# The convolution's products ahead of the expert's second layer in TensorE's slot order

### Which function is being tuned?

```python
xn = ln_c(x)                                   # over channels
off = conv3x3(xn, offset_kernel) + offset_bias # 27 values a pixel: 18 offsets, 9 masks
# for each pixel and tap: four corners gathered at the shifted place, weighted, times sigmoid(mask)
bil = einsum("bhwkg,bhwkgc->bhwkc", w, samples) * mask
x = x + bil.reshape(..., 9 * 256) @ kernel + bias
t = x;  n = ln_t(t)
probs = softmax(n @ router_w.T);  rw, re = top_k(probs, 2);  rw /= rw.sum()
y = n + sum(rw[e] * (gelu(n @ w1[e] + b1[e]) @ w2[e] + b2[e]) for e in re)
out = t + y
```

### What does the change do?

In each slot, the call that makes the convolution's products moves from behind the tile's second layer (L1002) and the turn of the next tile (L1016) to ahead of both. What stands before them in the slot (the router's turns and logits, the sorting's two products) and behind them (the turn of the corner sums, the first layer) stays.

```diff
                     pe.matmul(dst, ones[:], total, start=False, stop=True).then_inc(placed, 1)
+                if 0 <= (q := slot - LAG) < SLOTS:
+                    conv(q)
                 if (i := TILE_AT.get(slot - L2)) is not None:
                     pe.wait_ge(gelu, 2 * KC * (i + 1))
...
                     ins.then_inc(x_tr, 1)
-                if 0 <= (q := slot - LAG) < SLOTS:
-                    conv(q)
                 if 0 <= (q := slot - TURN_LAG) < SLOTS:
                     pe.wait_ge(stt, 6 * q + 6)
```

### Where does the old version spend its time?

One profiled execution on the slowest core, in us unless ns is written; L12 is line 12 of the kernel. 1 busy time (PEld: TensorE's weight loads), 2 busy tenths in 40 slices (PEclk: granted clock), 3 DMA queues, 4 the chain that ended last, 5 costly groups with the idle time before them and its releaser, 6 DMA issues.

```text
span 2500.0 us, 48980 instructions
## 1 busy us (share of the span) xinstructions
PE 2301.5 (92%) x14358; PEld 2058.6 (82%) x14358; DVE 1968.1 (79%) x5904; ACT 1549.1 (62%) x3744; POOL 1691.1 (68%) x1703
## 2 busy tenths in 40 slices
PE   7799998978999999999999999999999998999795
PEld 6788888856898888889888987888878887888695
DVE  4789999867797789779987889778977988776243
ACT  4565555535666676667666676667666766666374
POOL 1657665776557777777777777777777777765445
PEclk9899999989999999999999999999999999999997
DMA  9999999989999999999999999999999999995465
GB/s 308 358 384 399 402 400 374 343 338 355 371 346 353 380 383 369 355 361 388 380 353 358 389 375 343 352 381 378 365 353 366 386 375 344 354 368 188 159 206 178
DMA packets 367330, 869.88 MB, mean 348 GB/s; under 512 B 49176, under 2 KB 178456, under 8 KB 366496
## 3 DMA queue, kind: packets, MB, share of 16 engines
q0 software_dynamic: 190464, 671.20, 71.8%
q1 hardware_dynamic: 175344, 193.96, 22.7%
q10 hardware_dynamic: 1264, 1.59, 0.2%
HBM read 729.67 MB, written 142.16 MB: 349 GB/s over the span
## 4 chain that ended last, share of the span: by engine, by line
PE 32%; DVE 29%; DMA 16%; POOL 11%; issue 7%; ACT 4%; ACTq 1%; SPq 0%; DVEq 0%; POOLq 0%
DMA arena<-corner_table,plan_st 12%; PE psum L969 12%; DVE arena L888 10%; DVE psum L888 8%; POOL arena L461 8%; PE psum L1057 6%; PE psum L1013 6%; PE psum L1041 3%; POOL usort L479 3%; DMA xin<-usort 2%; DVE acc L849 1%; PE psum L1031 1%; PE psum L1010 1%; PE psum L938 1%; DMA yg<-ysort,pos 1%
## 5 line engine op out<-in xcount | busy, mean ns | idle before, releaser
L461 POOL DMA_INDIRECT arena<-corner_table,plan_st x1152 | 1147.0, 996 | 504.7 <-issue 241.6
L969 PE MATMUL psum<-wc_sb,bt 128*128 128x256 f32 x4608 | 1106.3, 383 | 18.7 <-ACT bt L566 18.7
L969 PEld LDWEIGHTS psum<-wc_sb,bt 128*128 128x128 f32 x4608 | 847.5, 192 | 118.7 <-ACT bt L566 20.7
L888 DVE SCALAR_TENSOR_TENSOR psum<-arena,plan_st,psum 128x256 f32<-128x256 f32 x1788 | 742.2, 482 | 235.0 <-ACT psum L561 231.5
L561 ACT ACTIVATE psum<-arena,plan_st 128x256 f32<-128x256 f32 x894 | 402.3, 475 | 224.8 <-DMA arena<-corner_table,plan_st 177.2
L566 ACT ACTIVATE bt<-psum 128x512 f32<-128x512 f32 x576 | 339.3, 589 | 230.5 <-PE psum L1041 227.9
L1041 PE MATMUL psum<-ident,arena 128*128 128x128 f32 x2304 | 353.1, 276 | 61.8 <-DVE arena L888 45.7
L1041 PEld LDWEIGHTS psum<-ident,arena 128*128 128x128 f32 x2304 | 282.1, 142 | 147.1 <-DVE arena L888 77.6
L888 DVE SCALAR_TENSOR_TENSOR arena<-arena,plan_st,psum 128x256 f32<-128x256 f32 x894 | 386.5, 473 | 0.0
L888 DVE SCALAR_TENSOR_TENSOR arena<-arena,plan_st 128x256 f32<-128x256 f32 x774 | 315.5, 477 | 65.2 <-ACT arena L561 64.2
L493 POOL DMA_INDIRECT yg<-ysort,pos x256 | 248.8, 972 | 137.7 <-issue 74.4
(11 more groups left out here) (112 smaller groups left out, 1942.5 us busy)
## 6 DMA issues: line engine op xcount, KB each, us to landing
xin<-usort SPq DMA_DIRECT2D x164, 256.0 KB
ysort<-tile_buf SPq DMA_DIRECT2D x164, 256.0 KB, 5.4
arena<-in_x SPq DMA_DIRECT2D x64, 512.0 KB, 12.2
corner_table<-arena SPq DMA_DIRECT2D x128, 256.0 KB, 9.8
arena<-corner_table,plan_st POOLq DMA_INDIRECT x1152, 7.1
out<-acc SPq DMA_DIRECT2D x128, 128.0 KB
usort<-xin SPq DMA_DIRECT2D x20, 256.0 KB
usort<-zeros SPq DMA_DIRECT2D x20, 256.0 KB, 7.7
```

The lines of the kernel that those rows point to most:

```text
L461: pool.indirect_dma_start(ring[r], None, tables[s // BLOCKS], bass.IndirectOffsetOnAxis(ap=plan_st[:, v // HU, CORNERS, v % HU:v % HU + 1] ...
L888: dve.scalar_tensor_tensor(out=dst, in0=ring[(2 * slot + t) % RING][:, q * C:(q + 1) * C], scalar=plan_st[:, v // HU, q, v % HU:v % HU + 1 ...
L969: ins = pe.matmul(psum[:, h, t * C:(t + 1) * C], bt[:, q % 2, n:n + P], wc_sb[:, w:w + C], start=False, stop=k9 == TAPS - 1 and k == KC - ...
```

### How fast was the old version?

| | before |
|---|---|
| median of three runs | 2502.84 us |
| the profiled execution, its span | 2501.8 us, 2500.0 us |
| busy: TensorE, VectorE, ScalarE, GpSimd | 92%, 79%, 62%, 68% |
| TensorE from 1000 to 1600 us | 572.36 us of 600 busy, granted clock 1.00 |
| DMA share and rate from 1000 to 1600 us | 0.99, 367 GB/s |
| copy of the second layer's result, L606 | 164 times, 588 ns each |
| VectorE's corner sums, L888 | 482, 473 and 477 ns each, by form |

### Faster or slower?

The kernel needs nearly the same time, 0.21% more.

The changed kernel took 2505.94 us, median of 19 runs (2500.79 to 2513.78), against 2500.61 us for the kernel before in 19 runs beside them (2496.31 to 2506.38). The ratio is 1.0021, 95% interval 1.0013 to 1.0029: slower by 0.21%, some 5 us.

The account below looks back on a forecast made before the run. TensorE was taken to bound the kernel while the convolution runs, its work back to back. From 2503 us, 12 us gained and 13 us lost gave about 2504 us, 8 in 10 between 2484 and 2532 us.

Parts of the forecast that it names:

- the gain of 12 us on the token load: At the tile's turn on TensorE: most of 19.5 us of waits for the token load fit under a convolution; 12 us gained.
- the loss of 13 us: Second layer ends 1.73 us later against ScalarE, so the router's copy waits more often and TensorE's turns behind it; 13 us lost.
- 18 meetings of 0.7 us: Two ScalarE copies of about 0.6 us face one 0.44 us turn where a convolution covered them; 13 us in all.
- its slow case: Each of some 140 tiles holds ScalarE, then VectorE; corner turns wait 0.25 us more each, 35 us in all, giving 2538 us.
- the convolution seldom waits when it comes first: At the slot's head: the convolution's operand copy by ScalarE was already waited for by the slot before's turn, so few waits.
- The second layer's wait for the activation: At the second layer on TensorE: this wait is 2.0 us in 5 cases, so nothing to gain there.

### Why was the prediction right in the time, and where its steps were not?

The prediction said 2504 us, in 2484 to 2532 us, as a gain of 12 us and a loss of 13 us that nearly cancel; its chances were 0.39 for slower, 0.33 for faster and 0.28 for a change within 0.2%. Measured were 2505.94 us, slower by 0.21% (0.13 to 0.29%). The two terms came out near their sizes, 9.5 and 14.8 us, but the second was reckoned at a place that did not carry it, so its size, and with it the nearness of the total, is luck; and the range of 48 us is some nine times the effect.

**The main cause.** The kernel got slower because its second layer now stands behind the convolution, which costs 14.8 us, more than the 9.5 us that the tile's turn gains there. The reordering makes two changes of opposite sign. Putting the convolution ahead of the tile's turn gains: done alone, it took the kernel to 0.9962 of the time before (0.9950 to 0.9975), 9.5 us faster. Putting it ahead of the second layer as well loses more: the two kernels differ in nothing else, and the ratio to the kernel before goes from 0.9962 to 1.0021, 14.8 us. That the two make the 5 us measured follows from how the second is taken, as the difference; the second layer alone behind the convolution was not run.

**Why the second layer's place costs.** Its result is copied by ScalarE in the same slot, and the next slot's first corner stands behind that copy in ScalarE's list. With the convolution ahead, ScalarE's wait at the copy grew from 33.5 to 186.6 us between 400 and 2250 us, and VectorE's wait for the first corner from 231.3 to 256.0 us. In the chain of the changed kernel one case runs from the second layer's end at 1401.0 us over the copy, the first corner and VectorE's sums to a turn at 1409.08 us that waits 1.14 us. Copying one slot later, with TensorE's order as changed, cut ScalarE's wait to 58.3 us and gave back 8 us (ratio 0.9989, interval 0.9974 to 1.0004, against 1.0013 to 1.0029). So about half of the loss goes when ScalarE is held less. What the later copy may gain by itself is not separated from that: in the kernel before it cost 0.36%, but there it held up the token load too (41.5 us of waits against 19.5 us).

The Trainium skill, "TensorE: Matmul & The Clock Gate", section "Architectural detail: the array is 16× 32×32, not 1× 128×128", calls the queues of ScalarE and VectorE strictly first in, first out. The trace agrees on ScalarE: it stood idle 3.33 us before the copy, and the first corner, next in its list and with its gather landed before that idle time began, started only behind the copy.

**What stays open.** The other 7 us of the 14.8 us; by the two intervals it can be 2 to 12 us. The token load is not shown to be it: with the store of the result behind the load, no wait for the load is left, and the time is 1.0008 (0.9999 to 1.0017) with the copy in place and 0.9988 (0.9975 to 1.0002) with the later copy, which alone gave 0.9989. A cost of TensorE's own order is not seen either. Where a slot with a second layer and a tile's turn waits for nothing, TensorE needs the same 4.57 us from one turn of the corner sums to the next, before (the first two lines) and in the changed kernel (the last two); 4.57 us is also the median of the 44 slots of this kind in every kernel that was run.

```profile
1623.46 0.60 PE L1041 MATMUL psum<-ident,arena 128*128 128x128 f32 x4
...
1628.03 0.60 PE L1041 MATMUL psum<-ident,arena 128*128 128x128 f32 x4
```

```profile
1624.80 0.60 PE L1041 MATMUL psum<-ident,arena 128*128 128x128 f32 x4
...
1629.37 0.60 PE L1041 MATMUL psum<-ident,arena 128*128 128x128 f32 x4
```

Some 3 us lie at the end, behind the last turn of the corner sums, where nearly all tiles run without a convolution and with the copy in its old place: from that turn to the end of the profile the three kernels with the second layer in its old place take 219.1 to 219.7 us, the five with it behind the convolution 222.0 to 223.1 us. About half of these 3 us is TensorE's clock (below); what starts it, no run shows. The later copy also holds up the copy of the turned sums (12.6 us of waits on TensorE, 15.1 us with the store moved too, against 2.6 us), so it may give back less than ScalarE's hold costs. And at which wait of TensorE the 14.8 us arrive is shown in the one case of the chain only: the sum of its waits from 400 to 2250 us is 108.0 us before, 104.2 us in the changed kernel and 103.8 us with the tile's turn alone moved.

**Step: the gain of 12 us on the token load.** A convolution ahead of the tile's turn was to cover most of its 19.5 us of waits. The size held, since the tile's turn alone behind the convolution gave 9.5 us. What the step left out is that the second layer works against it: the result later means the store later, and the next token load is behind the store in the queue. With the turn alone moved the token waits are 1.3 us; with the second layer moved too they are 9.2 us.

**Step: the loss of 13 us.** The direction held, the size by luck (14.8 us), and so did the first link, ScalarE held at the copy. The place where it reaches TensorE was wrong. The sum put it at the router's turns, which wait for what ScalarE copies: an estimated 18 meetings of 0.7 us. These waits did grow, 23.3 to 30.1 us, but the kernel with the tile's turn alone moved has 29.7 us of them and is 9.5 us faster than before. And with the convolution ahead of the router's turns all 30.1 us went, 38 us of new waits for VectorE appeared at the turn of the corner sums, and 5.8 us came back in the time. The route that the prediction kept for its slow case, ScalarE, then VectorE, then the turn of the corner sums, is the one in the chain. The rows show no growth there that would pay for the loss, though: that turn waits for VectorE 41.4 us before, 43.7 us in the changed kernel and 47.2 us with the tile's turn alone moved. The route's price of 0.25 us on each of 140 tiles, 35 us, was too high, as most holds of ScalarE are absorbed: the later copy took 128 us of them away (186.6 to 58.3 us) and gave 8 us back.

**Step: the convolution seldom waits when it comes first.** Right: its waits for the copied operand were 18.7 us in 8 cases and are 17.9 us in 4. The second layer's wait for the activation gave nothing to gain, as said.

**Clock.** The granted clock is 0.97, 1.00 and 0.99 in the three stretches from 400 to 2250 us in both profiles, and its mean over the timed runs is 0.980 in the changed kernel and with the tile's turn alone moved, so it does not explain the 14.8 us. At the end it has a small part: TensorE stands idle for 6.9 us before and 7.7 us in the changed kernel, and the clock falls to the lower of its two levels, 1.2 GHz, for 6.8 us before and for 13.7 us in the changed kernel (granted clock 0.91 from 2320 to 2360 us before, 0.83 from 2323 to 2363 us in the changed kernel). The work from that idle time to the next tile's turn takes 6.97 us before and 8.57 us in the changed kernel, 1.6 us more.

### What carries over to other kernels?

When two blocks on a busy engine are exchanged, ask for each of them what the consumer's engine has queued behind the instruction that waits for it: a block whose reader stands ahead of critical work in another engine's list should stay early, and one whose reader has slack, such as a turn copied a slot later, can go behind a long block that covers its own input's wait. A reordering of several blocks is best tried block by block, since a gain of 9.5 us and a loss of 14.8 us looked like a small loss. A wait that is long in the list need not be time: when 30.1 us of waits were taken away at one place, 38 us appeared at the next, and the time fell by 5.8 us.

### What did the runs show of the hardware?

One thing of the clock: behind the same idle time of TensorE near the end (6.9 to 7.7 us), the stretch at 1.2 GHz lasted 6.8 us in all three kernels with the second layer in its old place and 13.7 us in all five with it behind the convolution; no run shows why. One thing of measuring: profiles of kernels that are alike in the early slots differed by up to 7 us in a stretch of 36 of them (slots 36 to 72: 135.7 to 142.5 us), more than the 5 us of the whole effect, so a single profile of each kernel cannot be relied on for its sign.
